# Host-side layouts, ids spread by DMA, a tenth picked table and smaller low parts in a recommender tower

## The edit

Everything of the weights, biases and W3 is laid out on the host as one array and comes in by one DMA of 1.84 MB (128 rows of 14 KB); the 512x128 dense input comes in already transposed; the id columns are sorted by their use. The ids of a picked table are no longer spread over the partitions by TensorE and ScalarE: one DMA for each table copies its 2 KB row to all 128 partitions (256 KB), ahead of the table on SyncE's queue, and VectorE compares these 32-bit integers with a column of row numbers. Table 7 (1,250 rows) is picked too, which leaves 16 gathers a tile in four groups of four. Picked tables are read over 128 partitions instead of 125 (on the host the three tables of 1,250 rows are padded to 1,280 and those of 1,000 to 1,024), in one DMA instead of two. The low part is made in pieces of 256 columns, each with its own signal. TensorE starts with ten 128x128 matmuls whose result is not used. The diff, cut to its core:

```diff
-HOT = (1, 4, 5, 12, 14, 16, 25, 2, 3)
-HOT_ROWS_MAX = 2048
-HOT_P = 125
-SPRAY_P = 112
-GROUPS = (4, 4, 4, 3, 2, 1)
+HOT = (1, 4, 5, 12, 14, 16, 25, 2, 3, 7)
+GROUPS = (4, 4, 4, 4)
+LOW_CHUNKS = 2
+WARM = 10
...
-            sp.dma_start(idx[:, 0, :], ids[0:P, :]).then_inc(first_ids_in, DMA)
-            sp.dma_start(idx[:, 1:, :], ids[P:, :].rearrange("(t p) f -> p t f", p=P)).then_inc(other_ids_in, DMA)
+            sp.dma_start(idx[:], idx_in.rearrange("p (t f) -> p t f", t=T)).then_inc(idx_in_sem, DMA)
             for h, f in enumerate(HOT):
                 if h >= TABS:
-                    sp.wait_ge(low_ready, h - TABS + 1)
-                n = chunks[h]
-                for p0, p1 in ((0, SPRAY_P), (SPRAY_P, HOT_P)):
-                    sp.dma_start(hot_tab[p0:p1, h % TABS, 0:n * D],
-                                 tables[f][p0 * n:p1 * n, :].rearrange("(p k) d -> p (k d)", k=n)
-                                 ).then_inc(hot_in[h], DMA)
+                    sp.wait_ge(low_ready, first_low[h - TABS + 1])
+                sp.dma_start(ids_all[:, h % TABS, :], hot_ids_in[h:h + 1, :].to_broadcast([P, B])
+                             ).then_inc(hot_ids_in_sem[h], DMA)
+                sp.dma_start(hot_tab[:, h % TABS, 0:chunks[h] * D],
+                             tables[f].rearrange("(p k) d -> p (k d)", k=chunks[h])).then_inc(hot_in[h], DMA)
                 if h == 0:
-                    sp.dma_start(dense_sb[:], dense.rearrange("(t p) d -> p t d", p=P)).then_inc(dense_in, DMA)
-                    sp.dma_start(rows[0:C1, :], b1.rearrange("(c p) -> c p", p=P)).then_inc(rows_in, DMA)
-                    sp.dma_start(rows[C1:C1 + C2, :], b2.rearrange("(c p) -> c p", p=P)).then_inc(rows_in, DMA)
-                    sp.dma_start(rows[C1 + C2:, :], W3.rearrange("(c p) o -> c (p o)", p=P)).then_inc(rows_in, DMA)
-                if h == TABS:
-                    sp.wait_ge(w1_zero, 1)
-                for row, k, n in w1_runs[max(h - TABS, 0) * len(w1_runs) // (NH - TABS):
-                                         max(h - TABS + 1, 0) * len(w1_runs) // (NH - TABS)]:
-                    sp.dma_start(w1_pair[k % P:k % P + n, k // P, :], W1[row:row + n, :]).then_inc(w1_pair_in, DMA)
+                    sp.dma_start(denseT[:], denseT_in).then_inc(dense_in, DMA)
...
-                pool.iota(minus_row[:, i:i + 1], [[0, 1]], base=0, channel_multiplier=-n,
-                          allow_small_or_imprecise_dtypes=True).then_inc(minus_row_ready, 1)
-
-            pool.memset(w1_pair[:], 0.0).then_inc(w1_zero, 1)
-            pool.wait_ge(first_ids_in, DMA)
+                pool.iota(row_of[:, i, :], [[1, KM]], base=0, channel_multiplier=n,
+                          allow_small_or_imprecise_dtypes=True).then_inc(rows_numbered, 1)
+            pool.wait_ge(idx_in_sem, DMA)
             for t in range(T):
-                if t == 1:
-                    pool.wait_ge(other_ids_in, DMA)
-                for v in turned_v[1:]:
-                    f = v - 1
+                for v in turned_v:
                     if t >= 2:
                         pool.wait_ge(turned, (t - 2) * NG + group_of[v] + 1)
-                    pool.indirect_dma_start(emb[:, t % 2, f, :], None, tables[f],
-                                            bass.IndirectOffsetOnAxis(idx[:, t, f:f + 1], 0)
-                                            ).then_inc(gathered[t % 2][f], DMA)
+                    pool.indirect_dma_start(emb[:, t % 2, slot[v], :], None, tables[v - 1],
+                                            bass.IndirectOffsetOnAxis(idx[:, t, slot[v]:slot[v] + 1], 0)
+                                            ).then_inc(gathered[t % 2][slot[v]], DMA)
...
-            def spread_ids(h):
-
-                pe.wait_ge(hot_ids_ready, 1 if h == 0 else 2)
-                if h == 0:
-                    pe.wait_ge(ident16_ready, 1)
-                else:
-                    pe.wait_ge(ids_copied, h)
-                for t in range(T):
-                    last = pe.matmul(ids_ps[:, t, :], hot_ids[:, h, t:t + 1].to_broadcast([P, P]), ident16[:],
-                                     start=True, stop=True)
-                last.then_inc(ids_spread, 1)
+            def warm():
+
+                pe.wait_ge(ident_ready, 1)
+                for _ in range(WARM):
+                    pe.matmul(zt_ps[:, 0, :], ident[:], ident[:], start=True, stop=True)
 
             def pick(h):
 
-                pe.wait_ge(hot_in[h], 2 * DMA)
+                pe.wait_ge(hot_in[h], DMA)
                 if h >= 2:
                     pe.wait_ge(vt_hot, h - 1)
                 acc = hot_ps[:, h % 2].rearrange("d t b -> d (t b)")
                 n = chunks[h]
-                for part in range(2):
-                    if part == 0:
-                        wait_high(pe, h)
-                    else:
-                        pe.wait_ge(low_ready, h + 1)
-                    for k in range(n):
-                        w = [high, low][part][:, h % 2, k * D:(k + 1) * D]
-                        if part == 0:
-                            pe.wait_ge(onehot_ready, first_chunk[h] + k + 1)
-                        last = pe.matmul(acc, w, onehot[0:HOT_P, h % 2, k, :],
-                                         start=(part == 0 and k == 0), stop=(part == 1 and k == n - 1))
+                for k in range(n):
+                    if h == 0:
+                        pe.wait_ge(high_ready, 1 if k < n // 2 else 2)
+                    elif k == 0:
+                        pe.wait_ge(high_ready, h + 2)
+                    pe.wait_ge(onehot_ready, first_chunk[h] + k + 1)
+                    pe.matmul(acc, high[:, h % 2, k * D:(k + 1) * D], onehot[:, h % 2, k, :],
+                              start=(k == 0), stop=False)
+                for k in range(n):
+                    if k % LOW_CHUNKS == 0:
+                        pe.wait_ge(low_ready, first_low[h] + k // LOW_CHUNKS + 1)
+                    last = pe.matmul(acc, low[:, h % 2, k * D:(k + 1) * D], onehot[:, h % 2, k, :],
+                                     start=False, stop=(k == n - 1))
...
-            spread_ids(0)
+            warm()
             for h in range(NH):
-                if h < NH - 1:
-                    spread_ids(h + 1)
                 pick(h)
-                if 2 <= h < NG + 2:
-                    turn(0, h - 2)
-                if h == 0:
-                    pe.wait_ge(rows_in, 3 * DMA)
-                    pe.transpose(zt_ps[:, 0, 0:C1 + 2 * C2], rows[:], ident[0:C1 + 2 * C2, 0:C1 + 2 * C2]
-                                 ).then_inc(rows_turned, 1)
+                if 3 <= h < NG + 3:
+                    turn(0, h - 3)
...
-            def copy_ids(h):
-                act.wait_ge(ids_spread, h + 1)
-                if h >= 2:
-                    act.wait_ge(onehot_ready, first_chunk[h - 1])
-                act.activation(ids_all[:, h % 2, :], ids_ps[:].rearrange("p t b -> p (t b)"), ACT.Identity,
-                               bias=minus_row[:, widths.index(chunks[h]):widths.index(chunks[h]) + 1]).then_inc(ids_copied, 1)
+            def place_dense():
+                act.wait_ge(dense_in, DMA)
+                act.copy(VT[:, :, 0], denseT[:]).then_inc(dense_placed, 1)
...
+                w = chunks[h] * D
+                if h == 0:
+                    act.copy(high[:, 0, 0:w // 2], hot_tab[:, 0, 0:w // 2]).then_inc(high_ready, 1)
+                    act.copy(high[:, 0, w // 2:w], hot_tab[:, 0, w // 2:w]).then_inc(high_ready, 1)
+                else:
+                    act.copy(high[:, h % 2, 0:w], hot_tab[:, h % TABS, 0:w]).then_inc(high_ready, 1)
...
-                if q == 0:
-                    act.copy(denseT[:, t * P:(t + 1) * P], turn_ps[:, 0, 0, :]).then_inc(denseT_ready, 1)
...
-            copy_ids(0)
+            act.wait_ge(ident_ready, 1)
+
+            act.activation(warm_up[:], ident[:, 0:1], ACT.Relu)
+            round_high(0)
+            place_dense()
             for h in range(NH):
                 if h < NH - 1:
-                    copy_ids(h + 1)
                     round_high(h + 1)
                 if h == 1:
-                    act.dma_start(w1_dense[:, 0, :], W1[0:D, :]).then_inc(w1_dense_in, DMA)
-                    act.dma_start(w1_dense[:, 1, :], W1[D + NPAIR:, :]).then_inc(w1_dense_in, DMA)
-                    act.dma_start(w2[:], W2.rearrange("(c p) o -> p c o", p=P)).then_inc(w2_in, DMA)
+                    act.dma_start(w_all[:], w_in_all).then_inc(w_in, DMA)
...
+                dve.wait_ge(hot_ids_in_sem[h], DMA)
                 if h >= 2:
                     dve.wait_ge(picked, h - 1)
-                dve.wait_ge(ids_copied, h + 1)
+                i = widths.index(chunks[h])
                 for k in range(chunks[h]):
-                    dve.tensor_scalar(onehot[:, h % 2, k, :], ids_all[:, h % 2, :], float(k), None,
```

(216 more changed lines are left out.)

28 lines of the change are left out of this document (7 added, 21 removed).

## What the kernel has to compute

```python
e = jnp.stack([tbl_0[ids[:, 0]], ..., tbl_25[ids[:, 25]]], axis=1)
all_vecs = jnp.concatenate([dense_proj[:, None, :], e], axis=1)      # 512 x 27 x 128, float32
interactions = jnp.einsum('bnd,bmd->bnm', all_vecs, all_vecs)
rows, cols = np.triu_indices(27, k=1)
z = jnp.concatenate([dense_proj, interactions[:, rows, cols]], axis=1)
h = jnp.concatenate([z, dense_proj], axis=1)                         # 607 wide
h = jnp.maximum(h @ W_top1 + b_top1, 0.0)                            # 607 x 512
h = jnp.maximum(h @ W_top2 + b_top2, 0.0)                            # 512 x 256
y = h @ W_top3
```

## The kernel as it stood

| | before |
|---|---|
| time, median of 3 runs | 116.43 us (116.4 to 120.37) |
| the profiled execution's own time | 117.4 us |
| its span in the profile | 115.5 us |
| mean granted TensorE clock | 0.956 |
| busy: PE, VectorE (DVE), ScalarE (ACT), GpSimd (POOL) | 81%, 53%, 37%, 65% of the span |
| bytes moved by DMA | 11.65 MB |
| of these by the 68 gathers (queue q0) | 4.46 MB |
| of these on SyncE's queue (q1) | 5.91 MB |

### Its profile

How to read it: one execution, slowest core, us unless ns; L and a number is a source line. 1 busy time by engine, 2 the same in 40 slices (tenths; PEclk the granted TensorE clock), 3 DMA queues, 4 the chain that set the end, 5 groups by cost and what they waited for, 6 DMA issues and landing times.

```text
span 115.5 us, 3554 instructions
## 1 busy us (share of the span) xinstructions
PE 93.3 (81%) x1505; PEld 77.7 (67%) x1505; DVE 61.0 (53%) x168; ACT 42.3 (37%) x84; POOL 75.6 (65%) x77
## 2 busy tenths in 40 slices
PE   0269999999993049999868499699969799699892
PEld 0146778887872047887657399688959679598880
DVE  6389989979984059779202522214550173403521
ACT  5223358568540093464051016013540154301222
POOL 7788777778777787878776776777777774000000
PEclk9999999999999755999999959999999999999999
DMA  2999999999988222111121221222121222000000
GB/s 22 242 272 238 223 238 271 251 232 204 241 227 204 81 66 62 26 48 45 37 60 51 53 67 45 51 67 53 45 72 47 51 64 55 0 6 6 6 3 0
DMA packets 6043, 11.65 MB, mean 101 GB/s; under 512 B 2171, under 2 KB 3207, under 8 KB 6027
## 3 DMA queue, kind: packets, MB, share of 16 engines
q1 hardware_dynamic: 3035, 5.91, 21.3%
q0 software_dynamic: 2176, 4.46, 16.1%
q10 hardware_dynamic: 816, 1.05, 3.9%
HBM read 11.41 MB, written 0.00 MB: 99 GB/s over the span
## 4 chain that ended last, share of the span: by engine, by line
PE 58%; DMA 20%; DVE 9%; issue 5%; SPq 3%; ACT 3%; ACTq 1%; DVEq 0%
DMA hot_tab<-in_tbl 20%; PE h_ps L310 18%; PE h_ps L384 11%; PE gram_ps L343 9%; PE turn_ps L326 6%; PE zt_ps L395 4%; PE h_own L395 3%; PE h_ps L358 3%; DVE onehot L551 3%; SPq L237 2%; PE zt_ps L403 2%; DVE VT L222 1%; DVE h L587 1%; ACT VT L475 1%; DVE low L559 1%
## 5 line engine op out<-in xcount | busy, mean ns | idle before, releaser
L276 POOL DMA_INDIRECT emb<-in_tbl,idx x68 | 73.4, 1079 | 20.6 <-issue 19.4
L310 PE MATMUL h_ps<-onehot,high 125*128 125x512 f32 x76 | 23.0, 453 | 7.5 <-ACT high L471 6.3
L551 DVE TENSOR_SCALAR onehot<-ids_all 128x512 fp32r<-128x512 f16 x76 | 27.2, 427 | 3.4 <-ACT ids_all L464 3.4
L310 PEld LDWEIGHTS h_ps<-onehot,high 125*128 125x128 f32 x76 | 15.8, 217 | 11.0 <-issue 7.8
L310 PE MATMUL h_ps<-onehot,low 125*128 125x512 f32 x76 | 19.6, 402 | 0.0
L343 PE MATMUL gram_ps<-VT 128*27 128x27 f32 x1024 | 12.5, 192 | 6.3 <-DVE VT L222 3.1
L310 PEld LDWEIGHTS h_ps<-onehot,low 125*128 125x128 f32 x76 | 14.6, 196 | 4.2 <-DVE low L559 1.2
L475 ACT COPY VT<-h_ps 128x512 f32<-128x512 f32 x9 | 10.9, 1210 | 16.4 <-PE h_ps L310 16.4
L343 PEld LDWEIGHTS gram_ps<-VT 128*27 128x27 f32 x1024 | 10.6, 104 | 9.1 <-issue 6.1
L559 DVE TENSOR_TENSOR low<-hot_tab,high 125x1024 fp32r<-125x1024 f32 (+1 forms) x9 | 11.4, 1271 | 5.7 <-ACT high L471 5.7
L384 PE MATMUL h_ps<-ZT,w_pair 128*128 128x128 f32 x96 | 13.8, 292 | 0.0
(11 more groups left out here) (41 smaller groups left out, 70.0 us busy)
## 6 DMA issues: line engine op xcount, KB each, us to landing
hot_tab<-in_tbl SPq DMA_DIRECT2D x7, 448.0 KB
hot_tab<-in_tbl SPq DMA_DIRECT2D x2, 560.0 KB
emb<-in_tbl,idx POOLq DMA_INDIRECT x68, 3.3
w_dense<-in_W_top ACTq DMA_DIRECT2D x2, 256.0 KB, 8.5
w<-in_W_top ACTq DMA_DIRECT2D x1, 512.0 KB, 18.9
hot_tab<-in_tbl SPq DMA_DIRECT2D x7, 52.0 KB
dense_sb<-in_r_dense_proj SPq DMA_DIRECT2D x1, 256.0 KB, 4.3
hot_tab<-in_tbl SPq DMA_DIRECT2D x2, 65.0 KB
```

The lines of the kernel that those rows point to most:

```text
L276: pool.indirect_dma_start(emb[:, t % 2, f, :], None, tables[f], bass.IndirectOffsetOnAxis(idx[:, t, f:f + 1], 0)).then_inc(gathered[t % 2] ...
L310: last = pe.matmul(acc, w, onehot[0:HOT_P, h % 2, k, :], start=(part == 0 and k == 0), stop=(part == 1 and k == n - 1))
L551: dve.tensor_scalar(onehot[:, h % 2, k, :], ids_all[:, h % 2, :], float(k), None, ALU.is_equal).then_inc(onehot_ready, 1)
```

## Forecast, written ahead of the run

Loads were taken to bind the picks: last table near 53.5 us, about 6.5 us more to gram near 60 us, then small tile-loop savings and about 1 us from the clock, giving 115 us, range 109 to 122.

## On the chip

The kernel now needs 11.0% more time.

The changed kernel took 130.18 us (median of 4 runs, 129.21 to 133.39), the kernel before 117.26 us (4 runs); the ratio is 1.110, 95% interval 1.092 to 1.128.

A forecast was written before the change was run, and what follows sets the result against it.

The forecast's parts named there:

- The gathers end near 91 us, so that they don't bind: GpSimd's gathers: 64 times about 1.38 us, ending near 91 us, earlier than before, so not the limit.
- VectorE needs 45 us if integer ids go at the rate of the cast, and stays behind the loads: VectorE in the picks: 2.87 us for eight one-hots, about 1.4 us for four low pieces, 45 us in all.
- The picks are bound by the loads at 250 GB/s, the last table lands near 53.5 us: Picks before gram: about 10.3 MB of loads beside gathers; last table near 53.5 us, gram near 60 us, about 1 us later.
- The strongest way to the other side: Loads move only 228 GB/s, last table near 59.5 us, kernel about 122 us; slower by over 2% was given 0.29.
- The lowered clock after the long table wait should cost about 1 us less: TensorE's clock, lowered after its long wait for a table (19.40 us before), was to cost about 1 us less.
- Gains that were taken for hidden: In the picks, saved id spreads and warm-up matmuls were to gain nothing visible, as the loads bind there.

## Afterwards

### Why the prediction was wrong

The measured outcome has one main cause. VectorE's one-hot comparison takes its row number from a column in SBUF instead of an immediate, and beside such comparisons GpSimd's gathers take longer, some of them until the run of comparisons is over. Between 6 and 52 us 18 gathers of 2.53 us were made, against 31 of 1.19 us before. The picks ended no later than before (the first `gram` began at 57.35 us instead of 58.70), but the last gather began at 110.24 us instead of 96.00, and the tile loop, which needs its rows, ended 11% later. With an immediate in place of the column, and nothing else different, the kernel took 107.71 us instead of 130.18 (it then picks other rows than the reference; with the ids turned into float16 by ScalarE and an immediate, which keeps the rows right, it took 109.46); with the column put into the kernel before, and nothing else, that kernel took 127.59 us instead of 117.53.

- **The gathers end near 91 us, so that they don't bind.** This step failed, and with it the forecast. It took 1.38 us a gather, with the pause behind it, from the trace of before and held it fixed, though the change rewrote what VectorE does in the same 50 us. Measured were 2.53 us and 0.30 us between two gathers, the last beginning at 110.24 us, and TensorE waited 13.8 us for rows. With the immediate the step is right: 1.07 us and the 0.30 us, the last beginning at 85.8 us.
- **VectorE needs 45 us if integer ids go at the rate of the cast, and stays behind the loads.** The rate was right for the 32-bit ids (2.87 us for eight with an immediate). The column made it 3.25 us, so VectorE took about 50 us in all (34.9 for comparisons, 15.2 for low parts) and had no pause from 6.2 to 55.4 us: it, and not the loads, was now the engine that the picks kept full. The prediction looked at the operand's type and not at where the second operand came from, and it asked what VectorE's work costs VectorE, not what it costs GpSimd.
- **The picks are bound by the loads at 250 GB/s, the last table lands near 53.5 us.** (The sum as written gives 53.2.) The rate was off by about a half: 409 and 390 GB/s from 8 to 14 and from 14 to 22 us in the changed kernel, and 373 to 403 between 10 and 28 us with float16 ids. The last table was asked for at 33.8 us already, and a table took 5.2 to 8.8 us to land. That gram still began near the forecast 60 us, at 57.35, is chance: faster loads and a slower VectorE nearly offset each other. The old rate was taken for the limit of 16 full engines. With each table loaded over 128 partitions in one transfer the kernel with float16 ids moved 373 and 403 GB/s from 10 to 22 us, where 112 and 16 partitions in two transfers gave 252 and 273 (from 22 to 28 us, 376 and 359), with the DMA share between 1.00 and 1.06 each time; putting the two transfers back cost about 4 us (113.68, one run, against 109.46). So a busy share near 1 did not mean here that the engines moved what they can. The Trainium skill, SBUF — State Buffer, section "The DMA setup-cost knee", advises 128 partitions and the largest single transfer; the two rates agree with that advice.
- **The strongest way to the other side**, loads at 228 GB/s and 122 us, named the wrong resource: loads got faster, and the loss came from GpSimd, which had been off the chain that ended last.
- **The lowered clock after the long table wait should cost about 1 us less.** From 42 to 58.6 us, where the kernel before had 0.88 after its table wait, the granted clock was indeed 1.00. But in the tile loop its mean fell to 0.84, against 0.97 before, with slices of the profile at 0.5, the lower of its two levels (1.2 GHz), and TensorE, which waited for rows 14 times, was busy there for 58.0 us instead of 48.5. With the immediate, where TensorE does not wait for rows, the clock was 1.00 and the busy time 47.0 us. How much of the loss is the clock's and how much the wait's was not separated; both go with the late gathers.
- **Gains that were taken for hidden.** Without the column operand the whole change is worth 8% (ratio 0.924), more than the 1 to 2 us forecast. In the profiles gram begins at 52.6 us instead of 58.7, since the loads no longer bind, and the tile loop takes 53.2 us instead of 56.8. How much of this belongs to the tenth picked table, the host layouts, the pieces or the warm-up matmuls was not separated.

Short low pieces are not the cause: with one low instruction per table the kernel still took 128.8 us. Full DMA engines are not, since gathers took 8.32 us at a DMA share of 0.07. Nor is a VectorE without pauses by itself, since comparing from PSUM kept VectorE 99% busy and the gathers at 1.0 us; what the column does beside a VectorE with pauses was not tried, since it hardly paused in either kernel with the column.

That last run also shows that the column alone is not enough to do harm. With ids read from PSUM the comparison takes 0.67 us, and the same column costs the gathers nothing (0.94 us, as beside an idle VectorE); with ids read from SBUF, at 0.406 us, it holds them up. The place, the type and the rate changed together there. The Trainium skill, SBUF — State Buffer, section "Who interferes with whom", says that VectorE in a two-port mode and GpSimd take turns by an exclusive lock on a shared pair of SBUF ports. The PSUM run does not contradict that. But with an immediate the comparisons were faster still (0.359 us) and cost a gather only 0.1 us (1.02 to 1.10 us against 0.94), so the rule alone gives no ground for the loss; what the column adds inside VectorE these traces do not show.

### What to carry to other kernels

When a change rewrites the instructions of VectorE beside gathers on GpSimd, cost it for both: read the mean time of a gather in the stretch where the two overlap, and don't carry over the old one. Beside such gathers prefer an immediate to a column in SBUF for long runs of VectorE comparisons of SBUF data; if per-partition values are needed, fold them into the data once on another engine, as ScalarE's bias did here. And load a tile in one transfer over all partitions before taking the DMA rate for a limit.

### What was not expected of the hardware

One operand of a VectorE instruction lengthened another engine's instruction from 1.07 us to 2.53 us on average and to 8.32 us at worst, while it cost VectorE itself 0.05 us a comparison. The average hides how uneven this is: four of the 18 gathers, of 5.00, 5.00, 5.34 and 8.32 us, make up 19 of the 26 us by which the 18 exceed gathers of 1.07 us. Each of the four met a low part and then lasted through the whole run of comparisons after it (22.66 to 27.66 us); another that also met a low part took 1.83 us (from 27.97 us), and one that lay within a run of comparisons passed in 1.28 us (from 21.07 us). What decides which gather is caught stays open.

The kernel before with the column operand began gram at 53.59 us instead of 58.70: its picks ended earlier, though its comparisons were slower. Slower gathers may leave the tables more of the DMA engines (21 instead of 31 gathers between 6 and 52 us); that this is the reason was not tried.
